# A state-space scan of two channel chunks in one instruction, inside a decoder layer

## The diff under test

A step now takes two chunks: 128 steps on 128x1024. The scan runs through both chunks in one instruction, with a decay of zero in the first column of each, so that the state of the first does not enter the second. Decay, C and state have one buffer each, the GpSimd product two (of twice the size). The sums of the two chunks have a PSUM bank each, in which they are gated and from which they are added, so the copy out of PSUM is gone; the gate's input is transposed ahead of the gating. The scheduler's costs are those of the new operations.

```diff
-STEPS = CH * NS
+PAIRS = CH // 2
+STEPS = PAIRS * NS
-N_DA, N_CB, N_DBU, N_H, N_HC, N_DT = 2, 2, 3, 2, 3, 7
+N_DBU, N_HC, N_DT, N_U = 2, 2, 6, 6
...
-SIDE_PER_STEP, SIDE_MOST = 1.25, 2.5
+SIDE_PER_STEP, SIDE_MOST = 2.5, 4.0
...
-                    nc.gpsimd.tensor_tensor(scan_in[:, k % N_DBU, :], dtu[:, c, :], b_all[:, n, :],
-                                            ALU.mult).then_inc(S["scan_in"], 1)
+                    nc.gpsimd.tensor_tensor(scan_in[:, k % N_DBU, :, :], dtu[:, c:c + 2, :],
+                                            b_all[:, n:n + 1, :].to_broadcast([P, 2, T]), ALU.mult).then_inc(S["scan_in"], 1)
...
-                    if k >= N_DA:
-                        act.wait_ge(S["scan"], k - N_DA + 1)
+                    if k:
+                        act.wait_ge(S["scan"], k)
...
-                    nc.scalar.activation(decay_ps[k % N_DA][:, :], dt_of(b, c), ACT.Exp,
-                                         scale=a_neg[:, c, n:n + 1]).then_inc(S["decay"], 1)
+                    for half in range(2):
+                        last = nc.scalar.activation(decay_ps[:, half, 1:T], dt_of(b, c + half)[:, 1:T], ACT.Exp,
+                                                    scale=a_neg[:, c + half, n:n + 1])
+                    last.then_inc(S["decay"], 1)
...
+                V.memset(decay_ps[:, :, 0:1], 0.0).then_inc(heads_zeroed, 1)
...
-                    V.tensor_tensor_scan(state[:, k % N_H, :], decay_ps[k % N_DA][:, :], scan_in[:, k % N_DBU, :],
-                                         0.0, ALU.mult, ALU.add).then_inc(S["scan"], 1)
+                    V.tensor_tensor_scan(state.rearrange("p a t -> p (a t)"), decay_pair[:, :],
+                                         scan_in[:, k % N_DBU, :, :].rearrange("p a t -> p (a t)"), 0.0, ALU.mult, ALU.add).then_inc(S["scan"], 1)
...
-                    V.tensor_tensor(state_c[:, k % N_HC, :], state[:, k % N_H, :], cb_ps[k % N_CB][:, :], ALU.mult).then_inc(S["times_c"], 1)
+                    c_n = cb_ps[:, :].rearrange("p (a t) -> p a t", a=1).to_broadcast([P, 2, T])
+                    V.tensor_tensor(state_c[:, k % N_HC, :, :], state, c_n, ALU.mult).then_inc(S["times_c"], 1)
...
-                    if k >= N_CB:
-                        pe.wait_ge(S["times_c"], k - N_CB + 1)
+                    if k:
+                        pe.wait_ge(S["times_c"], k)
...
-                    dve.wait_ge(*done("y_copy", b, c))
-                    gated = bank("g_T", b, c)
-                    V.scalar_tensor_tensor(gated[:, :], ybuf[:, :], 0.5, gated[:, :], ALU.mult, ALU.mult).then_inc(S["y_gate"], 1)
+                    dve.wait_ge(S["state_sum"], ((b * CH + c) // 2 + 1) * NS)
+                    dve.wait_ge(*done("g_mul", b, c))
+                    y = y_ps[c % 2]
+                    V.scalar_tensor_tensor(y[:, :], y[:, :], 0.5, gt[:, c % 2, :], ALU.mult, ALU.mult).then_inc(S["y_gate"], 1)
```

More of the change, by code:

```diff
@@ L56 @@
     "ln0_norm": 4, "ln0_T_copy": 4, "c_copy": 1, "c_affine": 1, "v_copy": 1, "p_exp": 4, "p_T_copy": 4, "pv_copy": 4,
-    "g_norm": 4, "g_tanh": 4, "y_skip": 4, "y_copy": 4, "ln2_norm": 4, "ln2_T_copy": 4, "logits_tanh": 1, "ffn_tanh": 4, "decay": STEPS, "weff_copy": 1, "wout_copy": 1,
+    "g_norm": 4, "g_tanh": 4, "y_skip": 4, "ln2_norm": 4, "ln2_T_copy": 4, "logits_tanh": 1, "ffn_tanh": 4, "decay": STEPS, "weff_copy": 1, "wout_copy": 1,
     "conv": 12, "u_gate": 4, "split": N_SPLIT, "e_round": 4, "dt": 4, "dtu": 4, "ln0_stats": 4,
@@ L73 @@
            "ffn_up": 1.9, "ffn_down_lo": 1.9, "ffn_down": 1.9, "weff": 4.0, "wout": 1.2,
-           "c_bcast": 0.45, "state_sum": 0.7},
+           "c_bcast": 0.45, "state_sum": 1.3},
     "act": {"u_copy": 0.65, "conv_first": 0.85, "conv_tanh": 0.65, "x_copy": 0.65, "dt_exp": 2.4, "ln": 4.6, "b_copy": 0.6,
             "ln0_norm": 0.85, "ln0_T_copy": 0.6, "c_copy": 0.4, "c_affine": 0.8, "v_copy": 0.4, "p_exp": 0.8,
-            "p_T_copy": 0.5, "pv_copy": 0.3, "g_norm": 0.85, "g_tanh": 0.65, "y_skip": 0.75, "y_copy": 0.6,
+            "p_T_copy": 0.5, "pv_copy": 0.3, "g_norm": 0.85, "g_tanh": 0.65, "y_skip": 0.75,
             "ln2_norm": 0.85, "ln2_T_copy": 0.6, "logits_tanh": 0.3, "ffn_tanh": 0.6, "weff_copy": 0.4, "wout_copy": 0.6,
-            "decay": 0.75},
+            "decay": 1.45},
     "dve": {"conv": 0.75, "u_gate": 0.67, "split": 0.6, "e_round": 0.42, "dt": 0.7, "dtu": 0.67, "ln0_stats": 0.67,
@@ L83 @@
             "x1_aggr": 0.17, "g_mul": 0.7, "y_gate": 0.7, "y_add": 0.69, "ln2_stats": 0.67, "ln2_aggr": 0.17, "route": 0.45,
-            "slots": 0.6, "ffn_silu": 0.68, "ffn_h": 0.66, "ffn_add": 0.67, "lat_sum": 0.7, "scan": 1.22, "times_c": 0.67},
+            "slots": 0.6, "ffn_silu": 0.68, "ffn_h": 0.66, "ffn_add": 0.67, "lat_sum": 0.7, "scan": 2.3, "times_c": 1.22},
     "pool": {"e_rest": 1.5, "log1p": 1.35, "x_bias": 1.35, "ln0_rstd": 1.2, "c_rstd": 1.2, "x1_rstd": 1.8, "ln2_rstd": 1.8,
-             "scatter": 1.35, "scan_in": 1.42},
+             "scatter": 1.35, "scan_in": 2.7},
     "sp": {"ctx": 0.5, "tile": 0.5, "shared": 0.5, "down": 0.5, "store": 0.5, "batch": 0.5, "blank": 1.0, "early": 3.0,
@@ L118, in needs, with of_chunk @@
 def needs(task, b, i):
-    c = i // NS if task in LOOP else i
     k, m = b * STEPS + i, b * CH + i
+    pair = k // NS
+    last = 2 * (i // NS) + 1 if task in LOOP else None
+    def of_chunk(task, m):
+        return task, m // CH, m % CH
     return {
@@ L124, in needs @@
         "x_proj": [("u_gate", b, CH - 1)],
-        "dt_proj": [("x_copy", b, 0), of_step("decay", NS * (m - N_DT + 1) - 1)],
+        "dt_proj": [("x_copy", b, 0), of_step("decay", NS * ((m - N_DT) // 2 + 1) - 1), of_chunk("dtu", m - N_DT)],
         "b_bcast": [("split", b, N_SPLIT - 1), of_step("scan_in", b * STEPS - NS + i)],
@@ L142, in needs @@
         "weff": [], "wout": [("lat_sum", 0, 0)],
-        "c_bcast": [of_step("times_c", k - N_CB), ("split", b, N_SPLIT - 1)],
-        "state_sum": [of_step("times_c", k)] + ([("y_skip", b, c), of_step("y_copy", 0)[:1] + divmod(b * CH + c - 1, CH)] if i % NS == 0 else []),
+        "c_bcast": [of_step("times_c", k - 1), ("split", b, N_SPLIT - 1)],
+        "state_sum": [of_step("times_c", k)] + ([("y_skip", b, last), of_chunk("y_add", 2 * pair - 1)] if i % NS == 0 else []),
         "u_copy": [("in_proj", b, i), ("conv",) + divmod(3 * m - 1, 3 * CH)],
-        "conv_first": [("u_copy", b, i), ("y_skip", b - 2, i), ("dtu", b - 2, i), ("x_proj", b - 2, 0)],
+        "conv_first": [("u_copy", b, i), of_chunk("y_skip", m - N_U), of_chunk("dtu", m - N_U), ("x_proj", (m - N_U) // CH, 0)],
         "conv_tanh": [("conv", b, 3 * i + 2), ("u_gate",) + divmod(m - 1, CH)],
         "x_copy": [("x_proj", b, 0), ("dt_proj", b - 1, CH - 1), ("split", b - 1, N_SPLIT - 1)],
-        "dt_exp": [("dt_proj", b, i), ("split", b, N_SPLIT - 1), of_step("decay", NS * (m - N_DT + 1) - 1), ("dtu",) + divmod(m - N_DT, CH)],
+        "dt_exp": [("dt_proj", b, i), ("split", b, N_SPLIT - 1), of_step("decay", NS * ((m - N_DT) // 2 + 1) - 1), of_chunk("dtu", m - N_DT)],
         "ln": [("e_rest", b, CH - 1)],
@@ L160, in needs @@
         "pv_copy": [("pv", b, i)],
[L161 to L164, removed]
+        "g_norm": [("x1_rstd", b, 0), ("g_T", b - 1, i), ("wout", 0, 0)],
+        "g_tanh": [("g_T", b, i), of_chunk("y_gate", m - 2)],
+        "y_skip": [("u_gate", b, i), of_step("state_sum", (m // 2 - 1) * NS)],
         "ln2_norm": [("ln2_rstd", b, 0), ("scatter", b - 1, TT * TOPK - 1), ("blank", 0, 0)],
@@ L169, in needs @@
         "weff_copy": [("weff", 0, 0)], "wout_copy": [("wout", 0, 0)],
-        "decay": [of_step("scan", k - N_DA), ("dt", b, c)],
+        "decay": [of_step("scan", k - 1), ("dt", b, last)],
         "conv": [("conv_first", b, i // 3)],
@@ L176, in needs @@
         "dt": [("log1p", b, i)],
-        "dtu": [("dt", b, i), of_step("scan_in", (b - 1) * STEPS + (i + 1) * NS - 1)],
+        "dtu": [("dt", b, i), of_step("scan_in", (b - 1) * STEPS + (i // 2 + 1) * NS - 1)],
         "ln0_stats": [("tile", b, i)], "ln0_aggr": [("ln0_stats", b, i), ("ln0_rstd", b - 1, i)],
@@ L194, in needs @@
         "lat_sum": [],
-        "scan": [("decay", b, i), ("scan_in", b, i), of_step("times_c", k - N_H)],
+        "scan": [("decay", b, i), ("scan_in", b, i), of_step("times_c", k - 1)],
         "times_c": [("scan", b, i), ("c_bcast", b, i), of_step("state_sum", k - N_HC)],
@@ L203, in needs @@
         "scatter": [("slots", b, N_SLOTS - 1), ("route", b, N_ROUTE - 1), ("ln2_norm", b, TT - 1), ("blank", 0, 0)],
-        "scan_in": [of_step("scan", k - N_DBU), ("dtu", b, c), ("b_copy", b, i % NS)],
+        "scan_in": [of_step("scan", k - N_DBU), ("dtu", b, last), ("b_copy", b, i % NS)],
         "ctx": [("ln0_T", b - 1, TT - 1)],
@@ L250, in due @@
     if task in GATED:
-        return b + (i + 1) / CH
+        return b + (i // 2 + 1) / PAIRS
+    if task == "y_skip":
+        return b + (i // 2) / PAIRS - 0.1
     if task in MOE:
@@ L406, in decoder_layer @@
```

(97 more changed lines are left out.)

21 lines of the change are left out of this document (10 added, 11 removed).

## The program it belongs to

```python
def step(state, inp):                       # over 512 time steps
    d, b, c, u = inp
    dA = jnp.exp(d[..., None] * A)          # 512 channels x 16 states
    state = state * dA + (d * u)[..., None] * b[:, None, :]
    y = jnp.einsum('bdn,bn->bd', state, c)  # sum over the 16 states
    return (state, y)
...
y = y + D[None, :, None] * x
y = y * silu(z)                             # z: the normalised attention output
return jnp.swapaxes(y, 1, 2)
```

## Baseline

| what | value |
|---|---|
| median of 3 runs | 1169.62 us (1164.85 to 1171.13) |
| the profiled execution's own time | 1164.07 us |
| its span | 1161.5 us |
| VectorE busy in the span | 818.7 us (70%) |
| GpSimd's product with B (L711), 256 | 335.6 us, mean 1321 ns |
| scan (L1223), 256 | 306.4 us, mean 1213 ns |
| product with C (L1232), 256 | 164.0 us, mean 675 ns |
| decay (L910), 256 | 176.3 us, mean 690 ns |
| broadcast of C (L1425), 256 | 120.1 us, mean 472 ns |
| transposes that sum (L1434), 1024 | 191.0 us, mean 323 ns |
| convolution term (L953), 48 | 47.2 us, mean 984 ns |

### Its profile

One profiled execution on the slowest core, in us unless ns is written; L12 is line 12 of the kernel. 1 busy time (PEld: TensorE's weight loads), 2 busy tenths in 40 slices (PEclk: granted clock), 3 DMA queues, 4 the chain that ended last, 5 costly groups with the idle time before them and its releaser, 6 DMA issues. The chain is left out here.

```text
span 1161.5 us, 11670 instructions
## 1 busy us (share of the span) xinstructions
PE 893.7 (77%) x3258; PEld 494.7 (43%) x3258; DVE 818.7 (70%) x1481; ACT 445.8 (38%) x757; POOL 556.9 (48%) x514
## 2 busy tenths in 40 slices
PE   4575888767897577688678758997869698898892
PEld 1144633444554244554345246553444243443341
DVE  5399967999999969899899389999945132222231
ACT  2764437543643364444334653542320021121120
POOL 5486523864554975844376474553733111222222
PEclk8676658756889887879789865889879898999997
DMA  6530000000001203000011300001183579888943
GB/s 232 215 129 19 18 19 19 1 1 1 1 18 37 76 26 117 19 1 19 19 43 45 103 10 1 1 19 36 41 315 135 195 246 316 285 294 282 299 84 45
DMA packets 35709, 109.86 MB, mean 95 GB/s; under 512 B 7200, under 2 KB 7904, under 8 KB 31552
## 3 DMA queue, kind: packets, MB, share of 16 engines
q1 hardware_dynamic: 25920, 97.79, 23.0%
q0 software_dynamic: 9728, 11.37, 5.5%
HBM read 84.67 MB, written 38.80 MB: 106 GB/s over the span
## 5 line engine op out<-in xcount | busy, mean ns | idle before, releaser
L711 POOL TENSOR_TENSOR ex_w<-ex_w 128x512 f32<-128x512 f32 x256 | 335.6, 1321 | 254.8 <-DVE ex_w L1223 248.0
L1223 DVE TENSOR_TENSOR_SCAN ex_w<-bank,ex_w 128x512 f32<-128x512 f32 x256 | 306.4, 1213 | 6.2 <-ACT bank L910 3.6
L910 ACT ACTIVATE bank<-ex_w,a_neg 128x512 f32<-128x512 f32 x256 | 176.3, 690 | 265.9 <-DVE ex_w L1223 263.9
L1434 PE MATMUL bank<-cf,ex_w 128*128 128x128 f32 x1024 | 191.0, 323 | 1.3 <-DVE ex_w L1232 1.3
L1425 PE MATMUL bank<-bc_parts,cb 96*128 96x512 bf16 x256 | 120.1, 472 | 76.5 <-DVE ex_w L1232 76.0
L1434 PEld LDWEIGHTS bank<-cf,ex_w 128*128 128x128 f32 x1024 | 160.5, 171 | 38.6 <-issue 20.0
L1232 DVE TENSOR_TENSOR ex_w<-ex_w,bank 128x512 f32<-128x512 f32 x256 | 164.0, 675 | 12.3 <-PE bank L1434 8.6
L1650 POOL DMA_INDIRECT out<-ex_out,ex_token x32 | 49.6, 1550 | 199.9 <-DVE ex_token L1623 177.2
L1401 PE MATMUL bank<-xT,shw 128*128 128x512 f32 x256 | 127.7, 643 | 6.7 <-DVE fth L1202 5.4
L1547 PE MATMUL ex_bank<-ex_w,ex_rowsT 128*128 128x512 f32 x256 | 126.8, 620 | 1.5 <-ACT ex_rowsT L1589 1.5
L1425 PEld LDWEIGHTS bank<-bc_parts,cb 96*128 96x128 bf16 x256 | 28.5, 111 | 140.1 <-DVE ex_w L1232 128.3
(11 more groups left out here) (173 smaller groups left out, 1204.1 us busy)
## 6 DMA issues: line engine op xcount, KB each, us to landing
ex_w<-expert_w SPq DMA_DIRECT2D x32, 1536.0 KB, 8.7
shw<-shared_w SPq DMA_DIRECT2D x24, 512.0 KB, 3.9
rows_dram<-rowx SPq DMA_DIRECT2D x1, 8448.0 KB, 24.8
ex_rows<-rows_dram SPq DMA_DIRECT2D x32, 264.0 KB, 3.6
base<-x_in SPq DMA_DIRECT2D x4, 1024.0 KB, 6.5
xr<-x_in SPq DMA_DIRECT2D x16, 256.0 KB, 2.8
out<-base SPq DMA_DIRECT2D x16, 256.0 KB, 2.0
xr<-ctx_t SPq DMA_DIRECT2D x4, 512.0 KB, 3.2
```

Of the source, the lines that this page charges most:

```text
L711: nc.gpsimd.tensor_tensor(scan_in[:, k % N_DBU, :], dtu[:, c, :], b_all[:, n, :], ALU.mult).then_inc(S["scan_in"], 1)
L910: nc.scalar.activation(decay_ps[k % N_DA][:, :], dt_of(b, c), ACT.Exp, scale=a_neg[:, c, n:n + 1]).then_inc(S["decay"], 1)
L1223: V.tensor_tensor_scan(state[:, k % N_H, :], decay_ps[k % N_DA][:, :], scan_in[:, k % N_DBU, :], 0.0, ALU.mult, ALU.add).then_inc(S["scan" ...
L1434: ins = MM(y_ps[:, t * P:(t + 1) * P], src[:, t * P:(t + 1) * P], ident, start=first and t == 0, stop=last and t == TT - 1, is_transpose=True)
```

## On the chip

Slower: a run takes 1.2% more time than it did.

The changed kernel took 1181.16 us (1179.21 to 1186.78, 4 runs) against 1167.95 us: ratio 1.0121, 95% interval [1.0073, 1.0169], so slower, by between 0.7 and 1.7%. Measured again beside later experiments it was 1182.83 us against 1165.02 us, ratio 1.0155 [1.0117, 1.0193]. The time lies in the predicted range. The trace shows that a good part of it came from a place that the prediction does not mention.

A forecast was written before the change was run, and what follows sets the result against it. The prediction took VectorE to bound the kernel where the change acts, and summed over 128 paired steps: -15 - 8 + 12 + 18 = +7 us, so 1177 us, range 1146 to 1204.

The forecast's parts named there:

- The gain from merging: VectorE's scans and products in the loop: merging removes 0.12 us of fixed cost a pair, 128 pairs, 15 us less.
- The price of one decay buffer: Loop steps without side work: the two exponentials start only after the scan, losing 0.55 us a step; 12 us more.
- The price of the port: VectorE's side work in the loop waits longer beside GpSimd's products of twice the length; 18 us more.
- The gain from a lighter TensorE and a shorter gating chain: 128 broadcasts of C, 60 us, mostly off the path, and a shorter chain after each sum; 8 us less.
- The way to the other side: Side work fills every step, port waits don't grow, lighter TensorE shortens batch changes: about 1145 us; faster given 0.37.

## Review

### Why the prediction was right in its number, and where it was not

The prediction said 1177 us, 1146 to 1204; measured were 1181.16 us (1182.83 in the second measurement). Its sum described the loop alone: 15 us less from merging, 8 less from TensorE, 12 more for the decay's one buffer, 18 more for the port. In the profile the end of the loop came 6.5 us later, where the sum had said 7. That is luck: the gain from merging did not appear, and the terms for the decay and the port were larger than what could be shown of them. The rest of the slowdown lay in a tail of which it said nothing.

**The largest single cause of the measured slowdown is the order of two kinds of loads at the end of the loop: 9.2 us (0.79%) of the 1.55%, about half; the loop, in which the merge gained nothing, made the other 0.76%.** By the first measurement of the changed kernel (ratio 1.0121) the loads' share would be 0.45%, so the split is rough.

The scheduler put six loads of expert weights (9.2 MB) ahead of the last batch's shared weights, and TensorE stood 11.4 us for the latter. With the two loads of shared weights put back in front, and no other engine's order changed, the changed kernel took 1171.75 us, ratio 1.0076 to the kernel before instead of 1.0155. The converse holds too: the kernel before, with that order of loads and nothing else, went from 1165.21 to 1178.98 us. The prediction did not look at what the scheduler would do outside the loop.

What turned the order was the scheduler's plan. The two shared loads wait for the last product of the preceding batch's shared block, the expert loads for the last gating. Worked out again from the kernel's own table of costs, the plan ends these two at 854.5 and 859.9 us before and at 823.6 and 823.3 us in the changed kernel. So 0.3 us of planned time put the expert loads first; this is an accident of the order, and not a price of the merge. In the trace the block's last addition on VectorE was at 847.4 us before, ahead of the last gated sum. In the changed kernel it was at 857.7 us, among the final gated additions. The same plan ends the last gated sum 35.3 us earlier than before (825.4 against 860.7 us), where the trace has it 6.5 us later: the order inside the loop too is made for times that the chip doesn't keep. What an order made for the real times would give was not tested.

**The gain from merging, 15 us.** The step claimed that longer instructions save 0.06 us of fixed cost each, judged from the start-to-start distance of two scans or two products in a row, 2.25 and 1.17 us. The distances were right, and so was the fixed cost: two scans of 1213 ns against one of 2287 leave 0.14 us for one instruction, of which the overlap of 0.09 us was hidden already. (The two reductions that it started from, 0.56 and 0.68 us, give 0.20 us fixed rather than 0.15.) That the saving would carry over into a chain with one buffer was wrong, and this is the step that failed. In the kernel before, two scans stand side by side since state, decay and C have two buffers each, and neither waits for the other. With one buffer every scan waits for the product just ahead of it, and every product for its scan. A product of 1.22 us that is followed at once by a scan then takes 1.36 us from start to start, and 1.13 us where that wait is taken away. The records of scans and products did shrink by 35.1 us. But with the overlaps and gaps between those that follow each other directly they took 463.3 us before and 467.7 us after, 4.4 us more instead of 15 less. With the scan writing into a product buffer, so that it no longer waits for the product ahead (half of the decay left out in both kernels), the time fell from 1167.40 to 1151.19 us, and the sum just given from 464.2 to 448.8 us, 14.5 under that of the kernel before: the saving that the prediction had named was there once the chain was broken. The same removal with the whole decay in place was not run, and there the second exponential, which ends about when the product does, may take back part of it.

TensorE's lower granted clock in the loop (0.68 against 0.79 from 200 to 400 us) is a rival that was not tested apart. It does not account for the gain just told: with the scan freed of its wait the clock from 200 to 400 us was still 0.71, and the loop ended at 836.7 us instead of 857.2.

The Trainium skill, "VectorE: DVE Perf Modes", section "The DRAIN you can't avoid", says that a semaphore after each of eight copies costs nothing over one after the last. This case, with a product and a scan in place of copies, differs: the wait costs 0.23 us (1.36 against 1.13 us).

**The price of one decay buffer, 12 us.** The step said that a scan with no side work ahead of it waits for the two exponentials. The mechanism is there, but in few places: VectorE's waits for the decay ahead of a scan grew from 3.6 to 9.9 us, most of it in seven gaps of up to 2.5 us. With the second exponential of each step left out they were 5.7 us, and the kernel took 4.4 us less (1171.75 to 1167.40), so 12 us was too high. In the other 66 places where a scan follows a product directly, the gap of 0.13 us was the wait for VectorE's own product, and the decay hides behind it.

**The price of the port, 18 us.** The step said that side work on VectorE would wait longer beside GpSimd's longer products. The direction was right, and the mechanism is shown. VectorE's other operations took 18.6 us more in sum of records. GpSimd's product in two instructions of half the length gave back 9.1 us of time (1171.75 to 1162.67) and 9.6 us of those records; the other half may be a matter of where the new schedule puts the operations, which was not tested apart.

The Trainium skill, "SBUF — State Buffer", section "SBUF: two separate sides", calls the pair of ports that VectorE and GpSimd share an exclusive lock, held for the whole instruction. The trace agrees: an operation on 128x4 took 2.35 us beside a GpSimd product of 2.34 us, and 0.17 us with GpSimd idle.

**The gain from a lighter TensorE and a shorter gating chain, 8 us.** The broadcasts of C fell from 120.1 to 64.9 us, near the 60 us less that was said. What that gave to the time was not isolated.

**The way to the other side**, 1145 us, named waits on the port that don't grow. With the loads in order and GpSimd's product in halves the changed kernel took 1162.67 us, ratio 0.9967 [0.9939, 0.9995]: the merge is worth a little once its two side effects are undone, and more only where its chain is broken as well.

### What to carry to other kernels

Before an instruction is made twice as long at the cost of its second buffer, look at which neighbours of it are independent now: a merge that turns them into a chain gives back in handoffs what it saves in fixed cost. An instruction that holds a shared port should stay short even where its own engine has time to spare. When a scheduler makes the order, compare its orders on the DMA queue as well: a change in a loop can turn round two loads behind it, and here that was about half of the slowdown, turned by 0.3 us of planned time.

### What the runs showed of the hardware that was not expected

- A dependent instruction on the same engine costs visibly more than an independent one: 1.36 us against 1.13 us from a product of 1.22 us to the next scan, with the same operations in the same order (the scan's output went to another buffer).
- Two loads of 512 KB issued behind 9.2 MB on the same queue landed up to 25.2 us after issue, against 11.3 us at most before and 3.9 us in the median.
- An operation on 512 values that began 0.02 us behind a GpSimd product ran as long as that product, 2.35 us.
